# Layer 0 attention: the output product made per two heads, values replicated into two buffers, projections and scale turns one per half-step

### What is the reference?

```python
B, S, Dm = hidden_states.shape            # 4, 746, 128
q = hidden_states @ w_q                   # 512 wide: 8 heads of 64
k = hidden_states @ w_k
v = hidden_states @ w_v
...
s = jnp.einsum('qhd,khd->qhk', q / 8.0, k)
e = jnp.exp(s - s.max(axis=-1, keepdims=True))
attn = jnp.einsum('khf,qhk->qhf', v, e) / e.sum(axis=-1)
return attn.reshape(B, S, 512) @ w_out + b_out
```

### Which lines change?

The output product is made per pair: two halves of three tiles, one matmul each per tile, without accumulation over pairs; each half is added to `h` by one addition of three tiles. `oT0` then holds one pair. `vrep` has two buffers, `v0` has one. The values are projected in half-step 10 of the pair before (the first ahead of the loop), the queries in half-steps 0 and 1, the keys in half-steps 1 and 2, and the scale turns go to half-step 2 and to the other PSUM buffers. Side jobs of half-step 10 (turns of the next layer norms, turns of the router's logits) go to half-step 9.

```diff
-        jobs += [(0, "A0", q, m, 4), (1, "A0", q, m, 7), (2, "A0", q, m, 10)]
+        jobs += [(0, "A0", q, m, 4), (1, "A0", q, m, 7), (2, "A0", q, m, 9)]
...
-        jobs += [(0, "F0", q, m, 4), (1, "F0", q, m, 7), (2, "F0", q, m, 10), (3, "F0", q, m + 1, 11), (4, "F0", q, m + 2, 10)]
+        jobs += [(0, "F0", q, m, 4), (1, "F0", q, m, 7), (2, "F0", q, m, 9), (3, "F0", q, m + 1, 11), (4, "F0", q, m + 2, 9)]
...
@@ TensorE
-            def out_proj(b, t):
-                if t == 0:
+            def out_proj(n, half):
+                if half == 0:
                     for q in range(4):
-                        moved("O0", PAIRS * b + PAIRS - 1, q)
-                ring = accs[t % 2]
+                        moved("O0", n, q)
+                ring = accs[half]
                 opened(ring)
-                for c in range(PAIRS):
-                    ins = mm(ring.t[:, 0:P], oT0[:, c, t, :, :].rearrange("p i q -> p (i q)"),
-                             W["wo"][:, c, :], c == 0, c == PAIRS - 1)
-                filled(ring, ins, ("Y0", b, t))
+                for j in range(3):
+                    ins = mm(ring.t[:, j * P:(j + 1) * P], oT0[:, 3 * half + j, :, :].rearrange("p i q -> p (i q)"),
+                             W["wo"][:, n % PAIRS, :])
+                filled(ring, ins, ("Y0", n, half))
...
+            for i in range(2):
+                project0(0, "v", i, turn[i])
             for g in range(N0):
                 n, r = divmod(g, HALVES)
                 scores(g)
-                if r == 0 and n + 1 < NPAIR:
-                    for i in range(2):
-                        project0(n + 1, "q", i, turn[i])
-                if r == 1:
-                    for i in range(2):
-                        project0(n, "v", i, accs[i])
-                    if n:
-                        scale_turn(n - 1, turn)
+                if r == 0 and n >= 2:
+                    out_proj(n - 2, 1)
+                if r < 2 and n + 1 < NPAIR:
+                    project0(n + 1, "q", r, turn[r])
+                if r == 1 and n + 1 < NPAIR:
+                    project0(n + 1, "k", 0, turn[0])
+                if r == 2 and n:
+                    scale_turn(n - 1, accs)
+                if r == 2 and n + 1 < NPAIR:
+                    project0(n + 1, "k", 1, turn[1])
                 if BURST <= r < BURST + 6 and n:
                     values(n - 1, r - BURST)
-                if r == 11 and n + 1 < NPAIR:
+                if r == 10 and n + 1 < NPAIR:
                     for i in range(2):
-                        project0(n + 1, "k", i, turn[i])
-                for b, t in out_jobs(g):
-                    out_proj(b, t)
+                        project0(n + 1, "v", i, turn[i])
+                if r == 11 and n:
+                    out_proj(n - 1, 0)
                 side_turns("A0", g)
+            out_proj(NPAIR - 2, 1)
...
-            for t in range(NT):
-                out_proj(B - 1, t)
+            for half in range(2):
+                out_proj(NPAIR - 1, half)
...
@@ SyncE: copies of the values, now issued for pair n + 1 at the end of pair n
+            def values_copied(n):
+                for i in range(2):
+                    sp.wait_ge(*free_of["P0v", n, i])
+                if n >= 2:
+                    for i in range(4):
+                        sp.wait_ge(*fill_of["O0", n - 2, i])
+                for c in range(4):
+                    for i in range(4):
+                        sp.dma_start(vrep[n % 2][32 * i:32 * i + 32, c, :, :], v0[32 * c:32 * c + 32, :, :])\
+                          .then_inc(vrep_in, 16)
...
@@ ScalarE: evacuations in the order of the projections
                 if r == 2 and n:
-                    scale_turned(n - 1, turn)
+                    scale_turned(n - 1, accs)
+                if r == 2 and n + 1 < NPAIR:
+                    project0(n + 1, "k", 1, turn[1])
                 from_max()
...
-                if r == 11 and n + 1 < NPAIR:
+                if r < 2 and n + 1 < NPAIR:
+                    project0(n + 1, "q", r, turn[r])
+                if r == 1 and n + 1 < NPAIR:
+                    project0(n + 1, "k", 0, turn[0])
+                if r == 10 and n + 1 < NPAIR:
                     for i in range(2):
-                        project0(n + 1, "k", i, turn[i])
+                        project0(n + 1, "v", i, turn[i])
...
@@ VectorE
+            def add_out(n, half):
+                b = n // PAIRS
+                if n % PAIRS == 0 and half == 0:
                     shift_done(0, b)
-                add_tiles(h, b * NT + t, 1, accs[t % 2], ("Y0", b, t),
-                          accs[t % 2].t[:, 0:P].rearrange("p (a c) -> p a c", a=1))
+                add_tiles(h, b * NT + 3 * half, 3, accs[half], ("Y0", n, half),
+                          accs[half].t[:, 0:HALF].rearrange("p (a c) -> p a c", a=3))
...
                 if r == SCALED and n:
                     scaled_values(n - 1)
+                if r < 2 and n >= 2:
+                    add_out(n - 2, r)
                 if g:
                     probs_turned(g - 1)
                 if r == 0 and n:
                     reciprocals(n - 1)
-                for b, t in out_jobs(g - 1):
-                    add_out(b, t)
```

More of the change, by code:

```diff
@@ L240, in build @@
         pT0 = part(4 * NT * TP).rearrange("p (m x t c) -> p m x t c", m=2, x=2, t=NT)
[L241 to L246, removed]
+        sh1_w = W["sh1"].rearrange("p a c -> p (a c)")
+        vrep = [x.rearrange("p (c j n) -> p c j n", c=4, j=NT) for x in (attn2_w[:, 0:KB * P], sh1_w[:, 2 * TP:2 * TP + KB * P])]
+        v0 = attn2_w[:, KB * P:KB * P + TP].rearrange("p (j n) -> p j n", j=NT)
+        oT0, rT0 = (sh1_w[:, i * TP:(i + 1) * TP].rearrange("p (t i q) -> p t i q", t=NT, i=4) for i in range(2))
+        rs0 = sh1_w[:, TP:2 * TP]
         nm0, ss0 = (attn2_w[:, KB * P + TP + i * 32:KB * P + TP + i * 32 + 2 * HALVES].rearrange("p (m r) -> p m r", m=2)
@@ L432, in chunks @@
             return [(k, list(batch_tiles(m, b))) for k in range(m.k) for b in range(B) if len(batch_tiles(m, b))]
[L434 to L441, removed]
         def widths3(t):
@@ L526, in side_turns @@
                     if phase == 3:
-                        logits_in(what, q, accs if what == "F0" else turn)
+                        logits_in(what, q)
                     if phase == 4:
@@ L615, in values @@
                             ins = mm(ring.t[DH0 * x:DH0 * x + DH0, 0:NT * 32],
-                                     vrep[rows, c, j, DH0 * x:DH0 * x + DH0],
+                                     vrep[n % 2][rows, c, j, DH0 * x:DH0 * x + DH0],
                                      pT0[rows, n % 2, x, :, 32 * kb:32 * kb + 32], kb == 0, kb == KB - 1)
@@ L1174, in tokens_out @@
                              xn[:, b * NT:(b + 1) * NT, :]).then_inc(xs_out, 16)
+            def values_copied(n):
[8 more added lines that the diff above has]
+                          .then_inc(vrep_in, 16)
+            values_copied(0)
             for n in range(NPAIR):
@@ L1182, in _ @@
                                      qT[DH0 * (1 - j):DH0 * (2 - j), (n + 1) % 2, 0, :]).then_inc(q_in, 16)
[L1183 to L1191, removed]
                 if n >= PAIRS and n % PAIRS == 1:
                     tokens_out(0, n // PAIRS - 1)
+                if n + 1 < NPAIR:
+                    values_copied(n + 1)
             for i, m in enumerate(MIXES):
@@ L1475, in side_turns @@
                     if phase == 3:
-                        logits(what, q, accs if what == "F0" else turn)
+                        logits(what, q)
             def halves(x):
@@ L1506, in project0 @@
                 if kind == "v":
-                    if n >= 2:
-                        act.wait_ge(vrep_in, 256 * (n - 1))
-                    evac(ring, ("P0v", n, i), flat(v0[n % 2][:, 3 * i:3 * i + 3, :]), ring.t[:, 0:HALF])
+                    if n:
+                        act.wait_ge(vrep_in, 256 * n)
+                    evac(ring, ("P0v", n, i), flat(v0[:, 3 * i:3 * i + 3, :]), ring.t[:, 0:HALF])
             def scales(n):
@@ L1897, in logits @@
                 step(ins)
-            last_adds = {"0": [("Y0", NT - 2), ("Y0", NT - 1)], "1": [("Y1", NP1 - 1)],
+            last_adds = {"0": [("Y0", 0), ("Y0", 1)], "1": [("Y1", NP1 - 1)],
                          "2": [("O2", NT - 2), ("O2", NT - 1)], "3": [("O3", NT - 2), ("O3", NT - 1)]}
@@ L1909, in side_norms @@
                             for name, t in last_adds[stage[1]]:
-                                moved(name, q, t)
+                                moved(name, PAIRS * q + PAIRS - 1 if stage == "A0" else q, t)
                         elif stage != "A0":
@@ L1982, in scaled_values @@
                     see("O0", n, i)
-                    dve.tensor_tensor(oT0[:, n % PAIRS, :, i, :], ring.t[:, 0:NT * 32].rearrange("p (t q) -> p t q", t=NT),
```

(16 more changed lines are left out.)

### What does the profiler show before the change?

The page is one execution under the profiler, slowest core; times in us unless marked ns, Lnnn a source line. Parts: engine busy times, 40 slices in busy tenths (PEclk is TensorE's granted clock), DMA queues, the critical chain, the costliest instruction groups (busy, mean ns, idle before and its releaser), DMA issues. The chain is left out here.

```text
span 1790.0 us, 40561 instructions
## 1 busy us (share of the span) xinstructions
PE 1408.9 (79%) x15044; PEld 1023.7 (57%) x15056; DVE 1096.0 (61%) x2924; ACT 773.1 (43%) x1991; POOL 465.1 (26%) x458
## 2 busy tenths in 40 slices
PE   4888888898885686997657885599378778899896
PEld 2445545555554684675654663599356535688854
DVE  2788777787784535565535876655345233578757
ACT  1555364454451344554214552256134321478711
POOL 4000000000000435210562100255573023434274
PEclk8899999999997797998787997699789898999998
DMA  5232232222314220031215001123214000012221
GB/s 86 54 77 60 58 87 50 69 72 64 75 47 133 56 57 23 11 145 45 71 43 184 10 10 54 27 71 69 47 37 143 19 1 1 15 44 61 50 54 51
DMA packets 99474, 104.27 MB, mean 58 GB/s; under 512 B 18390, under 2 KB 77063, under 8 KB 98773
## 3 DMA queue, kind: packets, MB, share of 16 engines
q1 hardware_dynamic: 89365, 81.36, 17.2%
q0 software_dynamic: 9920, 20.34, 5.0%
HBM read 52.26 MB, written 18.31 MB: 39 GB/s over the span
## 5 line engine op out<-in xcount | busy, mean ns | idle before, releaser
L484 PE MATMUL wide<-shared 128*128 128x128 f32 (+2 forms) x3104 | 431.0, 360 | 54.5 <-ACT shared L1453 40.4
L484 PEld LDWEIGHTS wide<-shared 128*128 128x128 f32 (+2 forms) x3104 | 274.2, 180 | 152.8 <-ACT shared L1453 72.0
L484 PE MATMUL accs<-shared 128*128 (+6 forms) x2762 | 274.3, 265 | 59.1 <-DVE shared L2145 47.2
L484 PEld LDWEIGHTS accs<-shared 128*128 128x128 f32 (+2 forms) x2762 | 250.9, 171 | 70.8 <-issue 43.2
L1453 ACT ACTIVATE shared<-wide,attn_w 128x746 f32<-128x746 f32 x192 | 169.8, 884 | 231.7 <-DVE attn_w L1995 231.7
L1317 POOL TENSOR_TENSOR rstd<-ve,nhalf 128x6 f32<-128x6 f32 x35 | 47.0, 1343 | 796.5 <-DVE ve L1871 784.9
L1292 POOL DMA_INDIRECT shared<-xs,idx x172 | 177.4, 1032 | 281.6 <-PE turn L747 148.5
L1995 DVE TENSOR_REDUCE attn_w<-wide 128x1 f32<-128x746 f32 x192 | 176.3, 918 | 118.2 <-PE wide L484 117.8
L1453 ACT ACTIVATE shared<-wide,shared 128x128 f32<-128x128 f32 x564 | 158.4, 377 | 102.0 <-PE wide L484 69.0
L1971 DVE STREAM_TRANSPOSE shared<-shared 128x768 f32<-128x768 f32 x192 | 185.0, 963 | 0.2 <-ACT shared L1453 0.2
L484 PE MATMUL turn<-shared,attn_w 32*64 32x192 f32 x3072 | 152.6, 337 | 18.6 <-DMA attn_w<-attn_w 8.2
(11 more groups left out here) (318 smaller groups left out, 2170.0 us busy)
## 6 DMA issues: line engine op xcount, KB each, us to landing
attn_w<-w_sh SPq DMA_DIRECT2D x128, 96.0 KB, 2.1
attn_w<-attn_w SPq DMA_DIRECT2D x128, 96.0 KB, 2.1
ys<-shared SPq DMA_DIRECT2D x172, 64.0 KB, 1.5
shared<-in_L2w SPq DMA_DIRECT2D x32, 256.0 KB, 5.6
shared<-shared SPq DMA_DIRECT2D x30, 192.0 KB, 2.9
xs<-xn SPq DMA_DIRECT2D x14, 384.0 KB, 3.0
shared<-in_L3w SPq DMA_DIRECT2D x20, 256.0 KB, 5.8
shared<-in_L0w SPq DMA_DIRECT2D x16, 256.0 KB, 5.7
```

The lines of the kernel that those rows point to most:

```text
L484: return pe.matmul(o, l, r, start=start, stop=stop)
```

### How long did it take before?

| What | Value |
|---|---|
| Time, median of 3 runs | 1794.74 us (1792.64 to 1795.06) |
| Profiled execution: own time, span | 1791.75 us, 1790.0 us |
| Busy over the span: PE, PEld, DVE, ACT | 79%, 57%, 61%, 43% |
| Granted TensorE clock, mean | 0.897 |
| Stage of this attention, first maximum to last addition | about 52 to 565 us |
| In 53 to 560 us: PE, DVE, ACT busy | 429.55, 384.40, 252.51 us |
| In 53 to 545 us: DVE idle before a maximum, waiting for scores | 108.7 us in 100 waits, longest 4.3 us |

### Faster or slower?

The edit saved 2.5% of the run time.

| | before | after |
|---|---|---|
| Time, median of 3 runs | 1794.74 us | 1749.87 us (1747.39 to 1751.01) |
| Ratio, 95% interval | | 0.9747 (0.9732 to 0.9763): 44.87 us less |
| Profiled execution: own time, span | 1791.75, 1790.0 us | 1749.87, 1748.1 us |
| First maximum to last maximum of the stage | 50.24 to 541.74 us | 51.68 to 502.07 us |
| Last maximum to end of last addition | 24.3 us | 19.2 us |

The gain lies in this stage: its last addition ends at 566.06 us before and at 521.28 us after, 44.8 us earlier, while the two profiled executions differ by 41.9 us in all. The first two lines are busy time and granted clock of the loop, before and then after; the columns are the stretch and its length, then busy us (and instructions) of PE, PEld, DVE, ACT and POOL, the granted clock, DMA share and GB/s.

What follows compares the result with a forecast made beforehand. Neither TensorE nor VectorE was taken as full: VectorE waits for scores, longest where TensorE has lumped work. Terms 10 + 24 + 3 - 1.5 gave about 35 us less, so 1760 us, range 1742 to 1782.

Steps and rivals of the forecast that it cites:

- Direction and place: Layer 0 attention, about 53 to 565 us: about 35 us less; chances faster 0.91, same 0.04, slower 0.05.
- The pairs after a batch end: Pair after each batch's end: output tiles and ring hand-overs spread out, 37.85 to about 29.8 us, three times, 24 us.
- The ordinary pairs' net of 0.8 us: About 12 pairs: keys' boundary gain less what fuller half-steps 0 to 2 give back, 0.8 us each, 10 us.
- Keys: Pair boundary: moving the late-evacuated keys earlier saves perhaps 2.3 us a pair; fuller half-steps 0 to 2 return about 1.5.
- Larger additions: VectorE: 32 three-tile additions, at most 0.77 us each, against 24 small; up to 18 us more, mostly while waiting for TensorE.
- Tail and start: After the last pair, two additions instead of six, about 3 us less; first values projected before the loop cost 1.5 us.

### Why was the prediction right, and where its sum was short?

The main cause is the output product per pair: with it alone, in the kernel before, the time fell from 1795.85 to 1759.74 us, 36 of the 45 us. Before, each batch ended in six tiles made over four pairs, whose two PSUM buffers the next values product needed; TensorE waited 2.39 us for VectorE to add them, and then ran at half clock (granted 0.52 in 205 to 208 us), so that two maxima were 6.41 us apart where they are 2.46 us apart after. With everything of the change but the output product, the same wait of 2.39 us was followed by a clock of 1.00, and the two maxima were 4.78 us apart: the hand-over is the larger part of this stall, the low clock some 1.6 us of it. Per pair, the halves fall into half-steps in which TensorE had room: around the last half-step of pair 1 it was busy 0.59 of 3 us before (99 to 102 us).

- **Direction and place: right.** The prediction read the stage as two engines of which neither is full, with VectorE waiting for scores where TensorE has a lump. TensorE's busy time stayed at 421 us while the loop went from 492 to 452 us, and VectorE's waits for scores fell from 108.7 to 57.7 us. The total was forecast at 35 us less (1760 us, range 1742 to 1782) and came at 45 us less.
- **The pairs after a batch end (5, 9, 13): right.** It gave them 8 us each, 24 us, for the output tiles and the hand-overs of their buffers. They saved 25.4 us, and TensorE's wait of 2.39 us for the additions, once in each of them before, is gone. The low clock behind that wait was not in its account.
- **The ordinary pairs' net of 0.8 us: near in the mean, mis-sized for three.** The step that failed is "0.8 us in each of about 12 pairs", 10 us, which took the first pair of each batch (pairs 4, 8, 12) for an ordinary one. These held three of the six output tiles in half-steps 10 and 11, ahead of the next pair's start, and saved 10.0 us instead of 2.4: 7.6 of the 10 us by which the sum was short. With only the output product changed in the kernel before, they already saved 6.7 us, and 2.8 us of that came from the clock: before, TensorE started pairs 8 and 12 at the lower level and took 2.93 us for the queries, and with the output product per pair 1.56 us. The other nine pairs saved 0.6 us each in the mean, from 2.1 us saved in pair 1 to 0.4 to 0.6 us lost in pairs 6, 10 and 14. Those three still have a gap of 3.1 us at the next pair's start: in pair 6 half an output product and the router's logits, 2.40 us of TensorE, stand ahead of the next scores.
- **Keys: 2.3 us gained at the boundary and 1.5 given back: right inside the change, wrong as a saving of their own.** With only the keys put back to the last half-step in the changed kernel, the gap at a pair's start rose by 2.2 us, half-steps 1 to 3 fell by 1.4 us (pair 8), and the time rose by some 8 us (ratio to the kernel before 0.9791 instead of 0.9747). But with only the keys moved in the kernel before, the time rose by 4.4 us, to 1800.22 us: after the emptied half-steps TensorE's granted clock was 0.50 just as the next pair's queries came. Matmuls that nobody reads, put into them, brought the kernel back level with the kernel before (ratio 0.9999), but not below it: the gaps after half-steps 2 and 3, into which the keys had moved, were 2.0 us longer together (pair 1). In the full change the values and half an output product stand in the emptied half-steps. The prediction's 2.83 us for one pair's keys was a stretch of low clock (granted 0.50 in 226 to 228 us before); in 10 of 15 pairs the keys took 1.51 us. That does not touch its argument, which went by their late evacuation.
- **Larger additions, at most 0.77 us each, mostly hidden: right in the price, half right in the hiding.** They took 0.543 us each, 17.3 us in all, 11 us more than 24 additions at 0.256 us. The prediction put them where VectorE waits for TensorE. In the full change two of them fall in half-steps 0 and 1, through which VectorE runs without a wait in pair 4. In pair 1, which has none there, the gaps after half-steps 0 and 1 are 4.08 us together; in pairs 2, 4 and 5 they are 4.41 us, in pairs 3, 6 and 10 about 4.75 us. So 0.3 to 0.7 us a pair shows, of 1.09 us for two additions. Half an output product stands there too, and no run took the additions out.
- **Tail and start.** Predicted 3 us less and 1.5 us more; measured 5.1 us less (24.3 to 19.2) and 1.4 us more. The prediction gave the tail to its fewer additions. TensorE's wait ahead of the last values product also fell, from 8.16 us for the copies of the values to 5.31 us for an addition, and no run tells the two apart.
- **The second buffer of values** was given no part in the sum, and has none that is clear of the noise: with one buffer the changed kernel took 1751.19 us (ratio to before 0.9754, 0.9735 to 0.9773, against 0.9747).

On the price of the additions, the Trainium skill (VectorE: DVE Perf Modes, section "The TRN2 errata — SBUF-src ops pay a fixed extra latency per instruction") says that one large tile pays the fixed latency once where several small ones pay it each. The trace agrees: 0.543 us for 384 columns, against three times 0.256 us.

On the clock, the Trainium skill (TensorE: Matmul & The Clock Gate, section "HAM oscillation — how this bites in real kernels") says that waits between groups of matmuls throttle the array, so that the next group starts cold; it tells it of waits for DMA. The traces agree in part, for waits on other engines: the granted clock was 0.50 after TensorE had waited 1.96 us for ScalarE with only the keys moved, and 0.52 after it had waited 2.39 us for VectorE in the kernel before. But after the same 2.39 us in the kernel with everything but the output product it was 1.00.

### What carries over to other kernels?

Work saved up for the end of a batch costs more than its matmuls when its PSUM buffers are those of the next phase: spread it over the steps that have room, at the same amount of work, and ask who hands each buffer back, and after what. The same move of work off a boundary lost 4.4 us where nothing else took its place, broke even with idle matmuls there, and gained some 8 us beside the rest of the change: check the granted clock of the stretch that is emptied and the room in the one that is filled, not only the wait that is taken away. Two parts of a change can save the same wait, so measure each alone and each missing before crediting either.

### What did the runs show that was not expected?

Nine idle matmuls per pair, which nobody reads, made a program faster. With only the keys moved to half-step 2, the kernel took 4.4 us longer than the kernel before (1800.22 us, ratio 1.0024, 1.0010 to 1.0038); with the idle matmuls in the emptied half-steps as well it was level with it (1794.84 us, ratio 0.9999, 0.9987 to 1.0011). Without them TensorE waited 1.96 us for ScalarE ahead of the first scores of pair 2, and the granted clock was 0.50 (1.2 GHz) in the next 3 us; with them it was 1.00 (2.4 GHz) at the same place. The same queries took 2.93 us at the lower level and 1.56 us at the higher one.
